# A cross network over 32 embedded fields: fields quartered over the partitions, one load per block, squares by masks, and a new order of ScalarE

### What is the reference?

```python
def _cin_forward(x, Ws, bs):              # x: (1024, 32, 16)
    x0 = x
    h = x
    xs = []
    n_layers = len(Ws)                    # 3 layers of 128 maps
    for i in range(n_layers):
        B, F, E = x0.shape
        G = h.shape[1]
        z = (x0[:, :, None, :] * h[:, None, :, :]).reshape(B, F * G, E)
        y = jax.nn.relu(jnp.einsum('oc,bce->boe', Ws[i], z) + bs[i][None, :, None])
        if i != n_layers - 1:
            half = y.shape[1] // 2
            x_keep, h = (y[:, :half, :], y[:, half:, :])
        else:
            x_keep, h = (y, y)
        xs.append(x_keep)
    return jnp.sum(jnp.concatenate(xs, axis=1), axis=2)

e = jnp.stack([tbl_0[ids[:, 0]], ..., tbl_31[ids[:, 31]]], axis=1)
z = _cin_forward(e, [W0, W1, W2], [b0, b1, b2])
h = jnp.concatenate([z, dense_ctx], axis=1)            # 256 + 16
h = jnp.maximum(h @ W_top1 + b_top1, 0.0)              # 512
h = jnp.maximum(h @ W_top2 + b_top2, 0.0)              # 256
y = h @ W_top3
```

### What does the change do?

Partition 4p+q now holds field p with shift 1+4q+k for tile k, where before each quarter of 32 partitions held all the fields with shifts of its own. The scratch has two copies of the rows, `xall` is one load, and each block of `xsh` is one load over 128 partitions. The squares are taken over 128 partitions twice (before 64, 32 and 32 partitions), one of them scaled by a mask per partition, and the weights of the squares are composed with masks. The kinds of the pairs are permuted, with as many of each kind as before, and so is the order in which all four engines take them; ScalarE takes the squares just ahead of the biases of layer 1 where it took them first in a chunk.

```diff
...
-SHIFTS = [[1, 9, 13, 17], [9, 17, 21, 25], [5, 21, 25, 29], [13, 29, 33, 37]]
-TWICE = 3
-SQ = 3 * FIELDS
-SQ_HH, SQ_LH, SQ_HL = (slice(q * FIELDS, (q + 1) * FIELDS) for q in range(3))
-SQ_ROUND = slice(0, 2 * FIELDS)
-COPIES = 3
...
-LOADED = 16 * GROUPS
+LOADED = 16
...
-KIND = {1: "PDWPPWDW", 2: "DPPDWPWD"}
+KIND = {1: "PDWPPDWP", 2: "DPDWPWDW"}
...
 MADE = {1: list(range(PAIRS)), 2: [g for g in range(PAIRS) if g not in TAIL]}
-USE = {1: [2, 1, 0, 5, 7, 3, 6, 4], 2: [0, 1, 4, 3, 2]}
-TAIL_USE = [6, 5, 7]
+USE = {1: [2, 0, 1, 6, 3, 4, 5, 7], 2: [0, 1, 2, 3, 4]}
+TAIL_USE = [5, 7, 6]
 L0_PAIRS = 2
...
-def shift(k, quarter):
-    return SHIFTS[quarter][k // BLOCK] + k % BLOCK
...
-        def shifted_rows(first, tiles):
-            return bass.AP(tensor=scratch, offset=first * COLS,
-                           ap=[[ROWS * COLS, CHUNKS], [COLS, FIELDS], [1, tiles * COLS]])
+        def shifted_rows(b):
+            return bass.AP(tensor=scratch, offset=(FIRST + b * BLOCK) * COLS,
+                           ap=[[ROWS * COLS, CHUNKS], [COLS, FIELDS], [GROUPS * COLS, GROUPS],
+                               [1, BLOCK * COLS]])
         every_field = bass.AP(tensor=scratch, offset=0,
-                              ap=[[ROWS * COLS, CHUNKS], [COLS, FIELDS], [1, COLS]])
+                              ap=[[ROWS * COLS, CHUNKS], [COLS, FIELDS], [0, GROUPS], [1, COLS]])
         block = ctx.enter_context(nc.Block())
...
                 sp.wait_ge(scratch_written[s], 16 * GROUPS * (turn + 1))
-                for q in range(GROUPS):
-                    sp.dma_start(xall[s][q * FIELDS:(q + 1) * FIELDS, :], every_field[c]
-                                 ).then_inc(xall_loaded[s], 16)
+                sp.dma_start(xall[s][:, :], every_field[c]).then_inc(xall_loaded[s], 16)
                 for b in range(BLOCKS):
                     if b > 0:
                         block_free(b)
-                    for q in range(GROUPS):
-                        sp.dma_start(
-                            xsh[s][q * FIELDS:(q + 1) * FIELDS, b * BLOCK:(b + 1) * BLOCK, :],
-                            shifted_rows(SHIFTS[q][b], BLOCK)[c],
-                        ).then_inc(xsh_loaded[s][b], 16)
+                    sp.dma_start(xsh[s][:, b * BLOCK:(b + 1) * BLOCK, :], shifted_rows(b)[c]
+                                 ).then_inc(xsh_loaded[s][b], 16)
...
-                nc.gpsimd.tensor_tensor(zsq[:, :], sqfull[:, :], sqhigh[:, :],
+                nc.gpsimd.tensor_tensor(zsq[:, :], sqpart[:, :], sqhigh[:, :],
                                         ALU.subtract).then_inc(sq_low, 1)
...
-                gather_two(half, 3)
                 take_low(1, c, s, 0)
-                gather_two(half + 3, 1)
                 take_low(1, c, s, 3)
-                if not is_last(c):
-                    take_square_low(c + 1)
+                gather_two(half, 1)
                 take_low(1, c, s, 4)
+                take_low(1, c, s, 7)
+                gather_two(half + 1, 3)
                 if three_ahead:
                     free_buffer(b, next_turn)
                     stage_rows(c + 3, b)
-                if not starts_at_zero(c):
-                    take_low(2, c - 1, s - 1, 5)
+                if not is_last(c):
+                    take_square_low(c + 1)
                 if three_ahead:
                     rows_there()
                 gather_three(0, 3)
                 take_low(2, c, s, 1)
                 gather_three(3, 1)
-                take_low(2, c, s, 2)
+                take_low(2, c, s, 4)
             pool.wait_ge(rows_ready, 1)
...
-            act.wait_ge(w0_loaded, 3 * 16)
-            nc.scalar.copy(wsq[:, :], w0sq_sb[:, :]).then_inc(high_weights, 1)
+            act.wait_ge(w0_loaded, 4 * 16)
...
             def copy_x(c, s, turn):
-                act.wait_ge(xall_loaded[s], 16 * GROUPS * (turn + 1))
+                act.wait_ge(xall_loaded[s], 16 * (turn + 1))
                 if not starts_at_zero(c):
                     act.wait_ge(made["W"], number(0, c - 1, L0_PAIRS - 1) + 1)
                 nc.scalar.copy(xps, xall[s][:, :]).then_inc(xps_ready, 1)
             def square(c, s, turn):
-                act.wait_ge(xall_loaded[s], 16 * GROUPS * (turn + 1))
+                act.wait_ge(xall_loaded[s], 16 * (turn + 1))
                 wait(act, sq_low, c)
-                if starts_at_zero(c):
-                    act.wait_ge(zeroed, 2)
-                nc.scalar.activation(sqfull[SQ_ROUND, :].bitcast(fp32r), xall[s][SQ_ROUND, :], ACT.Square)
-                nc.scalar.activation(sqfull[SQ_HL, :], xall[s][SQ_HL, :], ACT.Square)
-                nc.scalar.activation(sqhigh[SQ_HL, :], xall[s][SQ_HL, :], ACT.Square
+                nc.scalar.activation(sqhigh[:, :], xall[s][:, :], ACT.Square)
+                nc.scalar.activation(sqpart[:, :], xall[s][:, :], ACT.Square, scale=masks_sb[:, 0:1]
                                      ).then_inc(sq_high, 1)
...
                     round_top("dense")
-                else:
-                    square(c + 1, b, next_turn)
-                take_high(1, c, s, 0)
-                take_high(1, c, s, 1)
+                for g in (0, 1, 3, 4, 5):
+                    take_high(1, c, s, g)
                 if not last:
                     copy_x(c + 1, b, next_turn)
-                take_high(1, c, s, 3)
-                take_high(1, c, s, 4)
-                take_high(1, c, s, 6)
+                take_high(1, c, s, 7)
                 if not first:
-                    take_high(2, c - 1, s - 1, 5)
-                    take_high(2, c - 1, s - 1, 7)
+                    take_high(2, c - 1, s - 1, 6)
                 if last:
                     g = last_made(2)
...
                     round_top("pool of half 0")
+                else:
+                    square(c + 1, b, next_turn)
                 pass_on1(c)
                 take_high(2, c, s, 0)
+                keep1(c, a)
                 take_high(2, c, s, 1)
-                take_high(2, c, s, 2)
                 if not first:
                     after_layer2(c - 1, b)
-                take_high(2, c, s, 3)
+                take_high(2, c, s, 2)
                 if last:
                     round_top("wt2")
                 else:
                     pass_on0(c + 1)
+                take_high(2, c, s, 4)
+                if not last:
                     keep0(c + 1, b)
-                keep1(c, a)
             copy_x(0, 0, 0)
...
             for c in range(CHUNKS - UNROLL, CHUNKS):
                 chunk(c, c % UNROLL, (c + 1) // 2)
-            take_high(2, CHUNKS - 1, CHUNKS - 1, 5)
-            take_high(2, CHUNKS - 1, CHUNKS - 1, 7)
+            take_high(2, CHUNKS - 1, CHUNKS - 1, 6)
             g = last_made(2)
             act.wait_ge(made[KIND[2][g]], number(2, CHUNKS - 1, g) + 1)
...
-            last = slice((GROUPS - 1) * FIELDS, GROUPS * FIELDS)
-            nc.vector.tensor_tensor(w0[:, 0:TWICE, :], w0a_sb[:, 0:TWICE, :], w0b_sb[:, 0:TWICE, :],
-                                    ALU.add).then_inc(w0_ready, 1)
-            nc.vector.tensor_tensor(w0[0:SQ, TWICE, :], w0a_sb[0:SQ, TWICE, :], w0b_sb[0:SQ, TWICE, :],
-                                    ALU.add).then_inc(w0_ready, 1)
-            nc.vector.tensor_copy(w0[last, TWICE, :], w0a_sb[last, TWICE, :]).then_inc(w0_ready, 1)
-            nc.vector.memset(sqfull[:, :], 0.0).then_inc(zeroed, 1)
-            nc.vector.memset(sqhigh[:, :].bitcast(fp32), 0.0).then_inc(zeroed, 1)
+            dve.wait_ge(w0_loaded, 4 * 16)
+            nc.vector.tensor_tensor(w0[:, :, :], w0a_sb, w0b_sb, ALU.add).then_inc(w0_ready, 1)
+            nc.vector.tensor_scalar(w0sq_part[:, :], w0sq_sb[:, :], masks_sb[:, 1:2], None,
+                                    ALU.mult).then_inc(w0sq_masked, 1)
             dve.wait_ge(high_weights, 1)
-            nc.vector.tensor_tensor(wsq[SQ_LH, :], w0sq_sb[SQ_LH, :], wsq[SQ_LH, :],
-                                    ALU.subtract).then_inc(low_weights, 1)
+            dve.wait_ge(w0sq_masked, 1)
+            nc.vector.scalar_tensor_tensor(wsq[:, :], wsq_high[:, :], masks_sb[:, 2:3], w0sq_part[:, :],
+                                           ALU.mult, ALU.add).then_inc(low_weights, 1)
             for n in (1, 2):
                 dve.wait_ge(high_weights, 1 + n)
...
                 layer1(c, s, turn, [4, 5, 6, 7])
+                take_low(1, c, s, 5)
                 if not first:
-                    make(2, c - 1, s - 1, 5)
-                take_low(1, c, s, 6)
-                if not first:
-                    make(2, c - 1, s - 1, 6)
-                    make(2, c - 1, s - 1, 7)
+                    for g in TAIL:
+                        make(2, c - 1, s - 1, g)
                 if not last:
                     dve.wait_ge(xps_ready, c + 2)
                     dve.wait_ge(xsh_loaded[b][0], LOADED * (next_turn + 1))
-                    for g in range(L0_PAIRS):
-                        layer0(c + 1, s + 1, g)
```

(101 more changed lines are left out.)

### What did one profiled run look like?

The page is one execution under the profiler, slowest core; times in us unless marked ns, Lnnn a source line. Parts: engine busy times, 40 slices in busy tenths (PEclk is TensorE's granted clock), DMA queues, the critical chain, the costliest instruction groups (busy, mean ns, idle before and its releaser), DMA issues.

```text
span 984.1 us, 13074 instructions
## 1 busy us (share of the span) xinstructions
PE 927.7 (94%) x3152; PEld 590.7 (60%) x3152; DVE 895.0 (91%) x827; ACT 606.4 (62%) x740; POOL 747.0 (76%) x516
## 2 busy tenths in 40 slices
PE   0379999999999999999999999999999999999999
PEld 0146666666666666666666666666666666666665
DVE  2259999999999999999999999999999999999992
ACT  1145666666666666666666666666666666666654
POOL 6458888888888888888898888888988888865520
PEclk9979999999999999999999999999999999999999
DMA  4897778777887788777877787778777877787000
GB/s 146 191 224 170 164 159 188 168 160 169 177 176 160 164 174 181 162 162 165 183 162 161 167 189 162 161 163 182 167 161 160 187 171 163 154 185 173 10 0 1
DMA packets 56291, 155.50 MB, mean 158 GB/s; under 512 B 17546, under 2 KB 34666, under 8 KB 39883
## 3 DMA queue, kind: packets, MB, share of 16 engines
q1 hardware_dynamic: 46536, 150.43, 68.5%
q0 software_dynamic: 8192, 2.11, 1.9%
q10 hardware_dynamic: 1539, 2.67, 0.8%
HBM read 148.85 MB, written 6.30 MB: 158 GB/s over the span
## 4 chain that ended last, share of the span: by engine, by line
DVE 44%; issue 26%; ACT 17%; PE 5%; DMA 3%; DVEq 2%; POOL 1%; ACTq 1%; SPq 0%
DVE dlow L709 12%; DVE banks L700 12%; DVE whole L700 8%; DVE whole L716 7%; DVE pfull L700 5%; ACT banks L499 4%; ACT kept L499 3%; ACT dhigh L525 3%; ACT phigh L525 3%; PE banks L837 3%; ACT sqfull L515 2%; DMA x_scratch<-gathered 1%; PE banks L861 1%; PE banks L915 1%; DMA gathered<-in_tables,rows_now 1%
## 5 line engine op out<-in xcount | busy, mean ns | idle before, releaser
L407 POOL TENSOR_TENSOR plow<-pfull,phigh 128x1024 fp32r<-128x1024 f32 x192 | 458.9, 2391 | 138.9 <-ACT phigh L525 136.9
L837 PE MATMUL banks<-whole,w_whole 128*128 128x512 f32 x640 | 298.5, 597 | 5.0 <-DVE whole L700 5.0
L396 POOL DMA_INDIRECT gathered<-in_tables,rows_now x256 | 246.6, 963 | 62.9 <-issue 52.0
L525 ACT CAST dhigh<-banks 128x1024 fp32r<-128x1024 f32 x160 | 162.4, 1015 | 211.0 <-DVE banks L700 210.3
L525 ACT CAST phigh<-pfull 128x1024 fp32r<-128x1024 f32 x192 | 201.3, 1048 | 76.1 <-DVE pfull L700 69.3
L700 DVE TENSOR_TENSOR pfull<-xsh,banks 128x1024 f32<-128x1024 f32 x192 | 230.0, 1212 | 6.7 <-ACT banks L499 6.5
L709 DVE TENSOR_TENSOR dlow<-banks,dhigh 128x1024 fp32r<-128x1024 f32 x160 | 194.8, 1218 | 27.4 <-ACT dhigh L525 27.4
L700 DVE TENSOR_TENSOR banks<-xsh,banks 128x1024 f32<-128x1024 f32 x160 | 195.6, 1223 | 9.9 <-ACT banks L499 6.8
L700 DVE TENSOR_TENSOR whole<-xsh,banks 128x1024 f32<-128x1024 f32 x160 | 193.7, 1211 | 0.0
L837 PEld LDWEIGHTS banks<-whole,w_whole 128*128 128x128 f32 x640 | 118.8, 189 | 112.4 <-issue 83.4
L837 PE MATMUL banks<-phigh,w_high 128*128 128x512 f32 x384 | 177.3, 462 | 0.0
(11 more groups left out here) (61 smaller groups left out, 636.4 us busy)
## 6 DMA issues: line engine op xcount, KB each, us to landing
xsh<-x_scratch SPq DMA_DIRECT2D x512, 256.0 KB, 4.8
xall<-x_scratch SPq DMA_DIRECT2D x128, 64.0 KB, 1.9
x_scratch<-gathered SPq DMA_DIRECT2D x128, 48.0 KB, 2.1
gathered<-in_tables,rows_now POOLq DMA_INDIRECT x256
wt_sb<-in_wt SPq DMA_DIRECT2D x2, 512.0 KB
pfull<-in_w_split ACTq DMA_DIRECT2D x1, 768.0 KB, 5.8
pfull<-in_w_split ACTq DMA_DIRECT2D x1, 640.0 KB, 4.2
w_whole<-in_w_whole ACTq DMA_DIRECT2D x1, 384.0 KB, 6.3
```

The lines of the kernel that those rows point to most:

```text
L396: pool.indirect_dma_start(out=gathered[s][:, n * EMBED:(n + 1) * EMBED], out_offset=None, in_=tables, in_offset=bass.IndirectOffsetOnAxis( ...
L407: nc.gpsimd.tensor_tensor(plow[k][:, :, :], pfull[:, k, :, :], phigh[k][:, :, :], ALU.subtract).then_inc(low["P"], 1)
L525: nc.scalar.copy((phigh if kind == "P" else dhigh)[k][:, :, :], full).then_inc(high[kind], 1)
L837: last = nc.tensor.matmul(y, w, z, start=start and m == 0, stop=stop and m == len(terms) - 1)
```

### What were the times without the change?

| | |
|---|---|
| Time, median of 3 runs (lowest to highest) | 989.35 us (988.8 to 990.63) |
| Profiled execution, its time / its span | 986.05 us / 984.1 us |
| TensorE matmul busy | 927.7 us (94%) |
| VectorE busy | 895.0 us (91%) |
| GpSimd busy | 747.0 us (76%) |
| ScalarE busy | 606.4 us (62%) |
| DMA, mean over the span | 158 GB/s |
| 500 to 530 us: TensorE, VectorE, ScalarE, GpSimd busy | 29.82, 29.42, 20.19, 24.86 of 30 us |
| 500 to 530 us: granted clock of TensorE, DMA share | 1.00, 0.78 |

### What was expected?

The prediction took VectorE to set the pace in the steady chunks, with TensorE as the limit of the gain. From 989 us it took 15 us (steady chunks) and 7 us (start), added 2 us for friction: 969 us, range 959 to 981.

### Did it help?

Faster: a run takes 2.9% less time than it did.

The kernel after takes 960.47 us, median of 4 runs (959.73 to 962.32), against 989.48 us (988.8 to 990.63): 29 us less, ratio 0.9709 with a 95% interval of 0.9692 to 0.9725. The profiled execution took 962.32 us, its span is 960.5 us; that of before was 986.05 and 984.1 us.

What follows compares the result with a forecast made beforehand.

Steps and rivals of the forecast that it cites:

- Both waits that it named: VectorE's wait for ScalarE's first `dhigh`, 0.5 us a steady chunk, and its 9.06 us standstill in the middle of chunk 0.
- The steady chunk: Squares leave ScalarE's path to the first `dhigh`; VectorE's wait of 0.5 us goes in 31 chunks: 15 us less.
- TensorE as the limit: Busy 29.82 of 30 us, TensorE may turn part of the 15 us into its own wait.
- all friction: 2 us left for new friction between the orders, raising the forecast from 967 to 969 us.
- That the squares had to move: Three square passes ahead of ScalarE's two roundings make `dhigh` late; moved behind layer 1's roundings, about 1.8 us leave the path.
- The start: Roundings first let VectorE go on with chunk 0, and fewer loads bring the first block earlier: 7 us counted for both.
- the one on the loads: At the start, a chunk's 16 loads, 7.38 us of issue, become 4; the first block comes about 2 us earlier.
- The way to a slower kernel: GpSimd's new list delays the square's low part; layer 0 1 us late in every chunk would give about 998 us.

### Why was the prediction right, and where its sum was wrong?

It foretold 969 us (959 to 981 us) for a kernel of 989 us; the kernel took 960.5 us, inside the range and 8.5 us below the forecast. Both waits that it named did go, but it gave the steady chunks too much and the start too little, and that these two misses cancel in part is luck. The main cause of the 29 us is that VectorE, which set the pace, no longer waits for ScalarE's first rounding of a chunk, neither in the steady chunks (14.4 us of such waits in 29 times from 120 to 940 us before, none after) nor in chunk 0, where that wait was 9.06 us. In the traces 14.2 us are won up to chunk 2 and 9.9 us in the 28 chunks from there to chunk 30. Two parts of the change remove this wait, each nearly alone: with the squares moved and nothing else the kernel took 967.3 us; with the loads over all partitions and two-pass squares, and every order as before, 962.6 us.

- **The steady chunk: right mechanism, mis-sized.** The step was: the squares leave the path, 0.5 us in 31 chunks, 15 us. The wait did go, but a chunk fell from 27.96 to 27.61 us only, which is 9.9 us in 28 chunks. There TensorE sets the pace: it is on the chain alone, with 27.60 us a chunk, and VectorE waits 0.2 us for ScalarE's biases, which wait for TensorE. With the squares moved alone, in the old layout, the chunk fell by 0.52 us, to 27.44 us, as much as the forecast said; the new layout gives 0.17 us of it back, since the same matmuls take TensorE longer there. With two matmuls of 0.23 us left out of every chunk, the chunk took 27.33 us and the time was 8.8 us less. The prediction had named TensorE as the limit, and took no more than 2 us off for all friction.
- **That the squares had to move: not needed.** It read the wait as one of place. Put back to the first place, with two passes instead of three, they leave the steady chunk at 27.61 us and cost 3.7 us in all. With the new loads and two passes, and every order as before, VectorE waited for this rounding only twice from 120 to 930 us, 2.2 us in all. The wait was 0.48 us and one pass is about 0.6 us, so dropping a pass looks to be enough; that is argued, since no run dropped the pass alone.
- **The start: 7 us forecast, 14.2 us measured** up to chunk 2. The step that failed is the one on the loads: 4 issues instead of 16, which brings the first block about 2 us earlier. VectorE did start on it 1.4 us earlier, at 28.76 instead of 30.14 us. But the step took the landing as it was, and the loads also move 403 GB/s instead of 220. From the issue of the scratch writes of chunk 1, queued behind the blocks of chunk 0, to the issue of the `xall` that waits for them it took 10.5 us before and 5.5 us after, and this `xall` was issued at 37.6 us instead of 45.5 us. The layout with the loads and the two-pass squares, with old orders, won 13.1 us here, the squares moved alone 4.1 us.
- **The way to a slower kernel did not happen.** GpSimd's new list could have made layer 0 late by 1 us a chunk; from 120 to 930 us TensorE waited for nothing.

Most of what makes the loads faster is the spread of their partitions. In the same stretch, 26 to 34 us, the rates were 220 GB/s for loads over 32 neighbouring partitions, 218 GB/s over 64 neighbours, 349 GB/s over every fourth partition and 403 GB/s over all 128 in one load, with the DMA engines busy 0.96 of the time or more in all four. The Trainium skill (SBUF — State Buffer, "Door 1: The DMA port swizzle") says that partitions 0 to 31 reach 8 of 16 ports and 0 to 63 the same 8; these rates agree with it. What lies between 349 and 403 GB/s was not tried. Loads over 64 neighbours made the kernel 19 us slower than the single ones.

Two things stay open. TensorE needs 27.44 us for a chunk in the old layout with the squares moved, and 27.60 us in the new one, with matmuls of the same number and kinds; in the chain it is 23.77 against 23.94 us for the same 86 records, and from one float32r matmul to the next 0.230 against 0.233 us, at a granted clock of 1.00 in both. As the new layout keeps 27.61 us with the old orders and with loads of 218 GB/s, neither the order nor the rate makes the difference; the cause was not tried further. And 5 of the 29 us are in no trace: the profiled execution of before took 3.4 us less than its median, that of after 1.9 us more.

### What carries over to other kernels?

When two engines are within a few tenths of a microsecond of each other in a period, as VectorE and TensorE here (27.33 and 27.60 us a chunk), removing the waits of the one is worth only the distance to the other; read the other's own sum from the chain before multiplying a wait by the number of chunks. Loads into on-chip memory are judged by their partitions first: here one load over all 128 moved 403 GB/s and loads over every fourth 349 GB/s, where loads over 32 or 64 neighbours moved 220 and 218 GB/s with busy DMA engines, and that shows where small transfers queue behind large ones, as at a kernel's start. When a change has several parts, a run with each part alone tells whether they add or remove the same wait.

### What did the runs show of the hardware that was not expected?

- Loads over 64 neighbouring partitions were no faster than over 32: 218 and 220 GB/s, DMA share 1.04 and 1.03.
- Loads over 32 neighbours whose source had 8 outer rows kept the DMA engines only 0.59 busy, at 185 GB/s, and the kernel took 993 us. So little more than half of the engines' time moved 84% of the 220 GB/s that all of it moved over 32 neighbours in the old layout.
- An issue of a load cost SyncE 0.46 us for 32 partitions in the old layout (16 in 7.38 us) and 0.71 us for 32 neighbours in the new one (16 in 11.41 us), whose source has one more dimension. The dimension is not all of it: for every fourth partition, without it, an issue took 0.63 us (16 in 10.15 us).
- A stream of matmuls with 86 records, the same in number and kinds, took 23.77 or 23.94 us in kernels that differ in layout.
